# Three first loads made one: input rows, context rows and first weight from one tile, with new engine orders

## The diff under test

The rows and the transposed context of stream 0 become columns of the tile w0, ahead of the biases and the first weight, and one transfer ("front") fills these 1,030 columns. The tensor w0 is now made for each core. The tiles of stream 0 are views of it, and the steps that waited for rows, context or first weight wait for the one transfer. The tensors x and ctxT hold stream 1 alone. WARM goes from 11 to 15 ahead of ("0 zT", 0) and from 7 to 1 ahead of ("0 ref", 0). Steps change places in the lists of all four engines; the first five of TensorE stay. No step is added or removed.

```diff
@@ -50,11 +50,12 @@
 EARLY_ROWS = WIDTH + EXPERTS + 2 * N_SEL
 CONST_NAMES = [("ident", P), ("even", 1), ("odd", 1), ("even_q", 1), ("odd_q", 1), ("quarter", HPG), ("key", P), ("falling", EXPERTS),
                ("cos_q", ROPE), ("sin_q", ROPE), ("cos_kT", P), ("sin_kT", P), ("cos_f", RD), ("sin_f", RD)]
-W0_NAMES = [("b_fc", KB), ("b_q", KB), ("b_k", KB), ("fc", KB * WIDTH), ("q", KB * WIDTH), ("k", KB * WIDTH),
+W0_NAMES = [("context", WIDTH), ("rows", WIDTH), ("b_fc", KB), ("b_q", KB), ("b_k", KB), ("fc", KB * WIDTH), ("q", KB * WIDTH), ("k", KB * WIDTH),
             ("v", KB * WIDTH)]
 SELW = N_SEL * SEL + N_SEL * LORA + N_SEL
 FIRST = P + 4
-AT_FC, AT_Q, AT_K, AT_V = (slice(0, 3 * KB + KB * WIDTH), *(slice(3 * KB + i * KB * WIDTH, 3 * KB + (i + 1) * KB * WIDTH) for i in (1, 2, 3)))
+BIASES = 2 * WIDTH + 3 * KB
+AT_FRONT, AT_Q, AT_K, AT_V = (slice(0 if i == 0 else BIASES + i * KB * WIDTH, BIASES + (i + 1) * KB * WIDTH) for i in range(4))
 W0F_NAMES = [("sel", KB * SELW), ("debias", KB * N_SEL), ("lift", WIDTH)]
 W1_NAMES = [("kvcv", KB * 2 * KVC), ("dq", KB * QC)]
 W1K_NAMES = [("kvcT", KB * P), ("kr", 2 * ROPE)]
@@ -89,18 +90,18 @@
     ('0 zT', 0), ('0 ref', 0), ('0 sup', 0), ('0 k', 0), ('0 q', 0), ('0 sup', 1), ('0 s', 0), ('0 ref rows', 0),
     ('0 zT', 1), ('0 v', 0), ('0 k', 1), ('0 ref', 1), ('0 t', 0, 0), ('0 v', 1), ('0 q', 1), ('0 t', 0, 1),
     ('0 s', 1), ('0 av', 0, 0), ('1 kv', 0), ('prep c sel',), ('0 ao', 0, 0), ('0 t', 1, 0), ('prep query',),
-    ('0f zT', 0), ('prep sel',), ('0f sel', 0), ('0 t', 1, 1), ('prep kr',), ('0 av', 1, 0), ('0 ref rows', 1),
-    ('1 k', 0), ('0 ao', 1, 0), ('0f onehot', 0), ('prep c dq',), ('0f mod', 0), ('1 zT', 0), ('1 kv', 1),
+    ('prep sel',), ('0f zT', 0), ('0 t', 1, 1), ('0f sel', 0), ('prep kr',), ('0 av', 1, 0), ('0 ref rows', 1),
+    ('1 k', 0), ('0f onehot', 0), ('0 ao', 1, 0), ('prep c dq',), ('0f mod', 0), ('1 kv', 1), ('1 zT', 0),
     ('1 qc', 0), ('0f zT', 1), ('1 r', 0), ('1 k', 1), ('0f sel', 1), ('1 q', 0, 0), ('prep sums',), ('1 q', 0, 1),
-    ('0f onehot', 1), ('ctx mean', 0), ('0f mod', 1), ('prep out', 0), ('1 zT', 1), ('1 qc', 1), ('1 r', 1),
-    ('1 qT', 0, 0), ('1 q', 1, 0), ('1 qT', 0, 1), ('1 q', 1, 1), ('1 s', 0, 0), ('ctx mean', 1), ('1 qT', 1, 0),
-    ('prep c in',), ('1 s', 0, 1), ('1 qT', 1, 1), ('prep out', 1), ('1 s', 1, 0), ('1 t', 0, 0), ('1 s', 1, 1),
-    ('1 t', 0, 1), ('prep 2T',), ('1 av', 0, 0), ('1 av', 0, 1), ('1 out', 0, 0), ('1 out', 0, 1), ('1 t', 1, 0),
-    ('1f zT', 0), ('1 t', 1, 1), ('1f kq', 0), ('1 av', 1, 0), ('1f rows', 0), ('1 av', 1, 1), ('1 out', 1, 0),
-    ('1f qk', 0), ('1 out', 1, 1), ('1f s', 0), ('1f zT', 1), ('1f kq', 1), ('1f rows', 1), ('1f t', 0, 0),
+    ('0f onehot', 1), ('ctx mean', 0), ('0f mod', 1), ('prep out', 0), ('1 zT', 1), ('1 qT', 0, 0), ('1 qc', 1),
+    ('1 r', 1), ('prep c in',), ('1 q', 1, 0), ('1 qT', 0, 1), ('1 q', 1, 1), ('1 s', 0, 0), ('ctx mean', 1),
+    ('1 qT', 1, 0), ('1 s', 0, 1), ('1 qT', 1, 1), ('prep out', 1), ('1 s', 1, 0), ('1 t', 0, 0), ('1 s', 1, 1),
+    ('1 t', 0, 1), ('1 av', 0, 0), ('1 av', 0, 1), ('1 out', 0, 0), ('1 out', 0, 1), ('1 t', 1, 0), ('1f zT', 0),
+    ('1 t', 1, 1), ('1f kq', 0), ('1 av', 1, 0), ('1f rows', 0), ('1 av', 1, 1), ('1 out', 1, 0), ('1f qk', 0),
+    ('1 out', 1, 1), ('1f s', 0), ('1f zT', 1), ('1f kq', 1), ('prep 2T',), ('1f rows', 1), ('1f t', 0, 0),
     ('1f t', 0, 1), ('1f qk', 1), ('1f av', 0, 0), ('1f s', 1), ('1f ao', 0, 0), ('prep c fc',), ('1f o', 0),
     ('1f t', 1, 0), ('1f out', 0), ('1f t', 1, 1), ('1f h', 0), ('1f av', 1, 0), ('1f router', 0), ('1f ao', 1, 0),
-    ('1f gu', 0, 0), ('1f o', 1), ('prep c q',), ('1f out', 1), ('1f gu', 0, 1), ('1f h', 1), ('1f m', 0, 0),
+    ('1f gu', 0, 0), ('1f o', 1), ('1f out', 1), ('1f gu', 0, 1), ('1f h', 1), ('prep c q',), ('1f m', 0, 0),
     ('1f router', 1), ('1f gu', 1, 0), ('1f gu', 1, 1), ('1f m', 0, 1), ('1f moe', 0, 0), ('1f m', 1, 0),
     ('1f moe', 0, 1), ('1f m', 1, 1), ('2 zT', 0), ('1f moe', 1, 0), ('2 s', 0, 0), ('1f moe', 1, 1), ('2 t', 0, 0),
     ('2 av', 0, 0), ('2 zT', 1), ('2 s', 1, 0), ('2f zT', 0), ('3 k', 0), ('2f out', 0), ('2 t', 1, 0), ('3 zT', 0),
@@ -114,20 +115,20 @@
 
 
 DVE_ORDER = [
-    ('0 ask', 0), ('0 z', 0), ('0 ask', 1), ('0 k', 0), ('0 z', 1), ('0 s', 0, 0), ('0 s', 0, 1), ('0 k', 1),
-    ('0 s', 1, 0), ('0 s', 1, 1), ('0 ao', 0, 0), ('0f ask', 0), ('prep c sel',), ('prep 2',), ('0f z', 0),
+    ('0 ask', 0), ('0 z', 0), ('0 ask', 1), ('0 z', 1), ('0 k', 0), ('0 s', 0, 0), ('0 s', 0, 1), ('0 k', 1),
+    ('0 s', 1, 0), ('0 s', 1, 1), ('prep c sel',), ('0 ao', 0, 0), ('0f ask', 0), ('prep 2',), ('0f z', 0),
     ('0f gate', 0), ('0f pick', 0), ('1 k', 0), ('0 ao', 1, 0), ('prep c dq',), ('1 ask', 0), ('0f ask', 1),
     ('1 qc', 0), ('prep ln',), ('0f z', 1), ('0f gate', 1), ('1 k', 1), ('0f pick', 1), ('1 q', 0, 0),
-    ('prep sums',), ('ctx mean', 0), ('1 ask', 1), ('1 q', 0, 1), ('1 qc', 1), ('prep 3', 0), ('1 q', 1, 0),
-    ('1 q', 1, 1), ('1 s', 0, 0), ('ctx mean', 1), ('prep c in',), ('1 s', 0, 1), ('1 p', 0, 0), ('1 p', 0, 1),
...
@@ -137,17 +138,17 @@
 ACT_ORDER = [
     ('0 zT', 0), ('0 sup', 0), ('0 ref', 0), ('0 q', 0), ('0 sup', 1), ('0 ref rows', 0), ('0 zT', 1), ('0 v', 0),
     ('0 ref', 1), ('0 t', 0, 0), ('0 s', 0, 1), ('0 q', 1), ('0 v', 1), ('0 t', 0, 1), ('0 av', 0, 0), ('1 kv', 0),
-    ('prep 2',), ('0 t', 1, 0), ('0 s', 1, 1), ('0f zT', 0), ('prep query',), ('prep sel',), ('0 t', 1, 1),
-    ('prep kr',), ('0f gate', 0), ('0 av', 1, 0), ('0 ref rows', 1), ('1 k', 0), ('0f y', 0), ('0f onehot', 0),
-    ('1 zT', 0), ('1 kv', 1), ('0f zT', 1), ('1 r', 0), ('prep sums',), ('1 k', 1), ('0f gate', 1), ('1 q', 0, 0),
-    ('0f y', 1), ('0f onehot', 1), ('1 q', 0, 1), ('1 zT', 1), ('1 r', 1), ('prep out', 0), ('1 qT', 0, 0),
+    ('prep 2',), ('0 t', 1, 0), ('0 s', 1, 1), ('0f zT', 0), ('prep sel',), ('0 t', 1, 1), ('prep kr',),
+    ('0f gate', 0), ('0 av', 1, 0), ('prep query',), ('1 k', 0), ('0 ref rows', 1), ('0f y', 0), ('0f onehot', 0),
+    ('1 kv', 1), ('1 zT', 0), ('0f zT', 1), ('1 r', 0), ('prep sums',), ('1 k', 1), ('0f gate', 1), ('1 q', 0, 0),
+    ('1 q', 0, 1), ('0f y', 1), ('0f onehot', 1), ('1 zT', 1), ('1 qT', 0, 0), ('1 r', 1), ('prep out', 0),
     ('1 q', 1, 0), ('1 qT', 0, 1), ('1 q', 1, 1), ('1 qT', 1, 0), ('1 s', 0, 0), ('1 qT', 1, 1), ('1 s', 0, 1),
-    ('prep out', 1), ('1 t', 0, 0), ('1 s', 1, 0), ('1 t', 0, 1), ('prep 2T',), ('1 av', 0, 0), ('1 av', 0, 1),
...
@@ -157,14 +158,14 @@
 
 
 POOL_ORDER = [
-    ('0 ask', 0), ('0 ask', 1), ('0 z', 1), ('prep sel',), ('0 z', 0), ('0 ref rows', 0), ('0f ask', 0),
-    ('0 ref rows', 1), ('1 ask', 0), ('0f ask', 1), ('ctx mean', 0), ('prep c in',), ('1 ask', 1), ('ctx mean', 1),
+    ('0 ask', 0), ('0 ask', 1), ('prep sel',), ('0 z', 0), ('0 ref rows', 0), ('0f ask', 0), ('0 z', 1),
+    ('0 ref rows', 1), ('1 ask', 0), ('ctx mean', 0), ('0f ask', 1), ('1 ask', 1), ('prep c in',), ('ctx mean', 1),
     ('masks', 0), ('masks', 1), ('1 p', 0, 0), ('1 p', 0, 1), ('1 p', 1, 0), ('1 p', 1, 1), ('1f ask', 0),
...
@@ -195,7 +196,7 @@
 
 
 
-WARM = {('0 zT', 0): 11, ('0 ref', 0): 7, ('0 k', 0): 3, ('0 v', 1): 1, ('1 zT', 0): 2, ('0f mod', 1): 1,
+WARM = {('0 zT', 0): 15, ('0 ref', 0): 1, ('0 k', 0): 3, ('0 v', 1): 1, ('1 zT', 0): 2, ('0f mod', 1): 1,
         ('1 qc', 1): 1, ('1f kq', 1): 1, ('2 s', 1, 0): 1, ('3 s', 0, 0): 2, ('3 s', 1, 0): 2, ('3f zT', 1): 1}
 
 
@@ -273,8 +274,9 @@
         ones, minus_half = sb("ones", P), sb("minus_half", 2)
 
 
-        x_in, x, z, zT = (sb_each(n, WIDTH) for n in ("x_in", "x", "z", "zT"))
-        cx, cxT = sb_each("cx", WIDTH + 2), sb_each("cxT", WIDTH)
+        x_in = [W0["rows"], sb("x_in1", WIDTH)]
+        x, z, zT = (sb_each(n, WIDTH) for n in ("x", "z", "zT"))
+        cx, cxT = sb_each("cx", WIDTH + 2), [W0["context"], sb("cxT1", WIDTH)]
         tA, tB = (sb_each(n, WIDTH) for n in ("tA", "tB"))
         hres, headsT, cxT_mid = tA, tA, x_in
         big = sb_each("big", 2048)
@@ -314,8 +316,9 @@
             ring.emptied = [sem(f"{name}_emptied{i}") for i in range(len(ring.banks))]
 
         loaded = {n: sem(f"{n}_loaded") for n in
-                  ["first", "fc", "k0", "q0", "v0", "w0f", "w1", "w1k", "w1q", "w1o", "w1f", "wm", "w2f", "w3", "w3f", "const", "causal", "rows", "late_rows", "qr"]}
-        x_loaded, cx_loaded, cxT_loaded = (sem_each(f"{n}_loaded") for n in ("x", "cx", "cxT"))
+                  ["first", "front", "k0", "q0", "v0", "w0f", "w1", "w1k", "w1q", "w1o", "w1f", "wm", "w2f", "w3", "w3f", "const", "causal", "rows", "late_rows", "qr"]}
+        cx_loaded = sem_each("cx_loaded")
+        x_loaded, cxT_loaded = ([loaded["front"], sem(f"{n}_loaded1")] for n in ("x", "cxT"))
         masks_loaded = sem("masks_loaded")
         x_stored = sem("x_stored")
         ones_ready = sem("ones_ready")
@@ -430,13 +433,10 @@
 
         @block.sync
         def _(sp):
```

(30 more changed lines are left out.)

## What the kernel has to compute

```python
def _L0_xattn_ref(ref_feat, sup_feat, W_fc, b_fc, W_q, b_q, W_k, b_k, W_v, b_v):
    sup = relu(sup_feat @ W_fc.T + b_fc)
    ref = relu(ref_feat @ W_fc.T + b_fc)
    q = (ref @ W_q.T + b_q).reshape(bs, N1, 16, 16)
    k = (sup @ W_k.T + b_k).reshape(bs, -1, 16, 16)
    p = softmax(einsum('bqhd,bkhd->bhqk', q, k) * (1.0 / sqrt(16)), axis=-1)
    out_h = einsum('bhqk,bkf->bhqf', p, sup)
    attn = einsum('bhqf,hjf->bqhj', out_h, W_v.reshape(16, 16, 256)).reshape(bs, N1, 256) + b_v
    return ref + attn
...
x = x + _L0_xattn_ref(_layernorm(x), ctx_2048, ...)
x = x + _L0_ffn_ref(_layernorm(x), ...)
x = x + _L1_xattn_ref(...)      # then _L1_ffn_ref, _L2_xattn_ref, _L2_ffn_ref, _L3_xattn_ref, _L3_ffn_ref
```

## Baseline

| | |
|---|---|
| time, median of 3 runs | 184.27 us (183.96 to 184.38) |
| profiled execution, its own time | 184.15 us |
| span of its slowest core (core 4) | 182.4 us; the cores 181.5 to 182.4 us |
| granted TensorE clock, mean | 0.999 to 1.000 of full speed on every core |
| busy: TensorE / VectorE / ScalarE / GpSimd | 167.2 (92%) / 121.1 (66%) / 91.5 (50%) / 65.8 us (36%) |
| chain that ended last, by engine | TensorE 49%, VectorE 29%, GpSimd 9%, issue 4%, DMA 4%, ScalarE 3% |
| HBM read over the span | 14.08 MB |

### Its profile

The page is one execution under the profiler, slowest core; times in us unless marked ns, Lnnn a source line. Parts: engine busy times, 40 slices in busy tenths (PEclk is TensorE's granted clock), DMA queues, the critical chain, the costliest instruction groups (busy, mean ns, idle before and its releaser), DMA issues.

```text
span 182.4 us, 3840 instructions; the slowest of 8 cores (181.5 to 182.4 us)
## 1 busy us (share of the span) xinstructions
PE 167.2 (92%) x1292; PEld 126.9 (70%) x1292; DVE 121.1 (66%) x546; ACT 91.5 (50%) x233; POOL 65.8 (36%) x101
## 2 busy tenths in 40 slices
PE   7899899999789999999978799899988989998994
PEld 7798779866455979676765575446867657685892
DVE  1047368898998899952493749669546797772631
ACT  3033978738335599956346452242326263675320
POOL 5016001113049956270190940200113498881200
PEclk9999999999999999999999999999999999999999
DMA  7899999849991000000000000000000000000001
GB/s 88 228 248 316 224 321 293 343 48 239 335 374 49 5 2 0 4 0 0 0 0 4 4 0 4 0 0 0 0 0 0 5 0 0 4 2 4 0 4 58
DMA packets 5891, 14.59 MB, mean 80 GB/s; under 512 B 2288, under 2 KB 4080, under 8 KB 5360
## 3 DMA queue, kind: packets, MB, share of 16 engines
q1 hardware_dynamic: 5728, 14.28, 28.0%
q10 hardware_dynamic: 144, 0.07, 0.1%
HBM read 14.08 MB, written 0.26 MB: 79 GB/s over the span
## 4 chain that ended last, share of the span: by engine, by line
PE 49%; DVE 29%; POOL 9%; issue 4%; DMA 4%; ACT 3%; SPq 0%; DVEq 0%; ACTq 0%
PE general_psum L1181 10%; DVE prob_rows L857 6%; POOL prob_rows L565 6%; PE general_psum L1188 5%; PE score_psum L1196 4%; DMA w<-in_w 4%; PE general_psum L1617 4%; PE general_psum L1471 3%; PE general_psum L1196 3%; PE score_psum L1645 2%; PE score_psum L1412 2%; PE general_psum L1658 2%; POOL prob_rows L573 2%; PE score_psum L1532 2%; PE general_psum L1551 2%
## 5 line engine op out<-in xcount | busy, mean ns | idle before, releaser
L495 POOL TENSOR_TENSOR rstd<-var_eps,minus_half 128x1 f32<-128x1 f32 (+1 forms) x18 | 10.3, 576 | 73.8 <-DVE var_eps L809 73.8
L1181 PE MATMUL general_psum<-const,prob_rows 128*128 128x128 f32 x194 | 26.7, 277 | 1.8 <-POOL prob_rows L565 1.6
L565 POOL TENSOR_TENSOR prob_rows<-prob_rows,peak 128x512 f32<-128x512 f32 x24 | 24.3, 1041 | 7.1 <-DVE peak L857 7.1
L1181 PEld LDWEIGHTS general_psum<-const,prob_rows 128*128 128x128 f32 x194 | 21.5, 141 | 6.6 <-POOL prob_rows L565 4.8
L690 ACT ACTIVATE probs<-general_psum 128x512 f32<-128x512 f32 x28 | 15.5, 598 | 5.1 <-PE general_psum L1181 4.7
L857 DVE CUSTOM_DVE_ANT_0 prob_rows<-score_psum,mask 128x128 f32<-128x128 f32 x64 | 13.8, 287 | 2.8 <-PE score_psum L1412 2.6
L1196 PE MATMUL score_psum<-wm,zT 128*128 128x512 f32 x32 | 14.3, 595 | 0.0
L597 ACT ACTIVATE zT<-general_psum 128x256 f32<-128x256 f32 x16 | 6.1, 383 | 15.9 <-PE general_psum L1181 15.7
L597 ACT ACTIVATE big<-general_psum 128x512 f32<-128x512 f32 x16 | 9.1, 596 | 5.8 <-PE general_psum L1181 5.5
L674 ACT ACTIVATE prob_rows<-prob_rows,peak 128x128 f32<-128x128 f32 x34 | 10.6, 392 | 2.5 <-DVE peak L857 2.4
L1205 PE MATMUL general_psum<-ones 128*128 128x128 f32 x56 | 10.0, 329 | 1.9 <-POOL ones L480 1.0
(11 more groups left out here) (271 smaller groups left out, 374.5 us busy)
## 6 DMA issues: line engine op xcount, KB each, us to landing
wm<-in_wm SPq DMA_DIRECT2D x1, 3072.0 KB, 31.8
w1o<-in_w1o SPq DMA_DIRECT2D x1, 2560.0 KB, 15.0
w1q<-in_w1q SPq DMA_DIRECT2D x1, 1280.0 KB, 13.2
w3f<-in_w3f SPq DMA_DIRECT2D x1, 1280.0 KB, 17.0
w<-in_w SPq DMA_DIRECT2D x3, 256.0 KB, 7.0
w<-in_w SPq DMA_DIRECT2D x1, 768.0 KB, 24.1
w1f<-in_w1f SPq DMA_DIRECT2D x1, 714.0 KB, 16.3
w_query<-in_qr SPq DMA_DIRECT2D x1, 384.0 KB, 15.5
```

The source lines that it names most:

```text
L565: G.tensor_tensor(part, part, spread(top[:, a * 4:a * 4 + 4], P), ALU.subtract).then_inc(rows_lowered[s], 1)
L1181: ins = T.transpose(bank[:, b * P:b * P + P], source[:, b * P:b * P + P], ident)
```

## Timing with the edit

Change in run time: +1.5%.

The changed kernel takes 186.73 us (median of 4 runs, 186.56 to 187.68) against 184.20 us of before: a ratio of 1.0147, 95% interval 1.0132 to 1.0162. It is 1.5% slower. The profiled execution took 186.84 us, with a span of 185.1 us on its slowest core, core 2. In this document the medians and ratios leave out one execution of an experiment, of 189.58 us, in which all four cores of one half of the chip showed a clock of 0.97.

The account below looks back on a forecast made before the run. It took the first loads and a short chain behind them as the bound where the change acts: 184.27 + 1.2 (late start) - 0.4 (fewer issues, new orders) = 185.1 us, with 183.3 to 186.7 holding it 8 times in 10.

Parts of the forecast that it names:

- the start term: At the first real product on TensorE: start moves from 8.24 to 9.4 us, 1.2 us later.
- the granted clock: TensorE's clock around the first products: the prediction gave it no term in its sum.
- the normalisation, hidden until now, would stand behind the landing: Start of stream 0: the 3.23 us from landed rows to copied transpose would follow the joined transfer's landing.
- the joined transfer would land at about 6.2 us and delay the start by 1.2 us: First load: 581 KB with constants reached at about 6.2 us, first product at 9.4; break-even landing 5.0 us.
- fewer issues and the new orders give back some 0.4 us: Two fewer issues ahead of the second stream's rows, and the new orders, may give back some 0.4 us.
- a late start passes on to the end: Rest of the kernel: same work, TensorE busy nearly throughout, so a late start reaches the end.
- The strongest way to the other side: First load lands before 4.8 us, weight's wait disappears, orders save 0.8 us: about 183.4 us; chance of faster 0.36.

## Review

### Why the prediction was wrong

The predicted direction was right, at a chance of only 0.49, and the size was not: 185.1 us was forecast, 0.8 us over before, with 186.7 as the upper bound, and 186.73 us was measured, 2.5 us over before. The steps that failed are the start term, put at 1.2 us where the slowest core showed 1.86, and the granted clock, put at nothing where it cost 1.45 us.

The main cause of the outcome is that the first rows arrive with the large transfer. With the rows alone given back their own small transfer, issued first, and everything else of the change kept, the kernel took 183.61 us instead of 186.73. Coming late, the rows cost twice: on the slowest core of the profile the first product started 1.86 us later (10.10 against 8.24), and TensorE, idle meanwhile, ran most of its first sixteen matmuls with the weight at half clock, for another 1.45 us. The new engine orders gave back 0.64 us. The weight itself was not late: its transfer ended at 7.06 us on that core, against 8.11 on the slowest core of before. What costs is that the rows' chain of some 3 us, which had run beside the weight's transfer, now stands behind it.

Point by point:

- **That the normalisation, hidden until now, would stand behind the landing: right.** It was put at 3.23 us from landed rows to copied transpose. After the change the first product starts 3.02 us after the rows (7.08 to 10.10 on core 2, 5.75 to 8.77 on core 4). The forecast's 3.23 us, read off before, held a little waiting behind warming products: there the normalised rows were ready at 5.12 us and their transpose began at 5.51.
- **That the joined transfer would land at about 6.2 us and delay the start by 1.2 us: right for the middle core, wrong for the one that counts.** The estimate mixed KB of 1,024 bytes with rates in units of 1,000, which moves it by less than 0.1 us. The eight cores had their rows at 4.61, 5.37, 5.56, 5.75, 6.53, 6.64, 6.82 and 7.08 us. The mean of the middle two is 6.14, but the time is that of the slowest core. Before, the first product came between 7.40 and 8.24 us on the eight cores; afterwards between 8.27 and 10.10. So the start term was 1.9 us, not 1.2. The spread was in the rows' landing before too, at 3.11 to 3.83 us, but much smaller, and there it was hidden. The Trainium skill says in DMA: Bandwidth & Descriptors, "Why a DMA increments its semaphore by 16 and not by 1", that only the full count of 16 tells that all data have landed. By that rule the small rows wait for the last part of the weight beside them, and the trace agrees: the transfer ends at 7.06 us and the statistics start at 7.08, instead of 3.14 before.
- **The granted clock: left out of the sum, and the step that failed most.** The forecast counted late products, but not what TensorE does while it waits. With 15 warming products it was done at 7.48 us on core 2 and had nothing until 9.12. Then, between 10 and 11 us, the clock fell to half, and the way from the first product to the first scores took 7.20 instead of 5.75 us. With 22 warming products ahead of the transpose instead of 15 the profiled cores kept their clock and the kernel took 185.80 us. Every execution of the changed kernel had two to four cores that lost clock, and one is enough to set the time. The Trainium skill, TensorE: Matmul & The Clock Gate, Part 1, gives 1.2 GHz as the clock of an idle array and 2.4 GHz as that of a busy one; the two levels of that core, 0.50 and 1.00 of full speed, agree. The 0.50 stands in windows in which TensorE was busy again (11 to 13 us), and the idle stretch before them still reads 1.00.
- **That fewer issues and the new orders give back some 0.4 us: right in sign, a little low.** The orders alone give 0.64 us: 161.41 us from the first scores to the last products before the change, 160.77 after it. With only the old orders put back into the changed kernel, this part of the span took 161.40 us. The fewer issues gave nothing that showed: with the context in its own transfer again, one issue more, the kernel took 183.66 us against 183.61.
- **That a late start passes on to the end: right.** Core 2 was 3.31 us late at the first scores and 2.67 us at the last products, and the orders explain all the difference.
- **The strongest way to the other side, one transfer landing before 4.8 us with no wait for the weight: the early landing came on a single core.** Core 3 had its rows at 4.61 us and started its first product at 8.27, no sooner than before (7.92 on that core), since the transpose stood behind fifteen warming products until 7.35 us. That the joining of large loads helps found no support: with the rows in their own transfer and the context joined to the weight or apart, the kernel took 183.61 and 183.66 us. The Trainium skill, DMA: Bandwidth & Descriptors, "Rules for kernel authors", advises to coalesce many small transfers into one and puts the overhead-bound ones under 64 KB; these three were 128, 128 and 259 KB, and joining them gained nothing here.

With the start term and the clock as measured in the profiled execution, the sum is 184.27 + 1.86 + 1.45 - 0.64 = 186.94 us, 0.1 us from that execution (186.84) and 0.2 us from the median.

### What to carry to other kernels

Join transfers only where their data are needed at the same moment: a small input that starts a chain of its own should keep its own transfer and its place ahead of the large one. When a load on the critical path gets later, price the idle stretch of TensorE as well, since the products behind it may run at half clock, and take the latest of all cores for the landing, not the mean. A tuned order list should be tried apart from the change that it comes with: here the orders were worth 0.6 us and the one load that came with them cost 3.1 (186.73 against 183.61).

### What the runs showed of the hardware that was not expected

**The same idle stretch cost the clock on one core and not on another.** In the profile of the changed kernel core 7 was idle for 2.35 us ahead of the transpose and stayed at 1.000, as did core 1 with 1.84 us and core 0 with 1.35 us, while core 2 fell after 1.64 us and core 5 after 2.13 us. With the old orders put back a core fell after 1.35 us. Which core pays was not foreseeable from the length of the gap in any of these runs. In these two profiles it went by when the rows landed: the five cores with their rows at 6.73 us or later fell, and the eleven with theirs at 6.64 us or earlier did not. With 22 warming products, two cores with rows at 6.85 and 7.64 us kept the clock. Sixteen cores in two executions are few, and no run tested why.

**The warming products ran at two speeds that the clock's column didn't show.** A warming product is two matmuls in the profile. On core 4 of before the first 22 matmuls took 4.66 us and the next 14 took 1.73 us, 0.21 and 0.12 us each, with a granted clock of 1.00 in every window of that time; the window from 4 to 5 us held 6 matmuls and the one from 5 to 6 us held 11. The Trainium skill, TensorE: Matmul & The Clock Gate, Part 1, says that throttled is the default state and activity releases it, which fits these durations better than the column. The moment seems to differ by core: the 30 warming matmuls of the changed kernel took 5.21 us on core 7 and 6.50 us on core 3. So a granted clock of 1.00 ahead of the first real product doesn't show that TensorE ran at full speed there.

```profile
1.01 4.66 PE L1205 MATMUL general_psum<-ones 128*128 128x128 f32 x22 [1.01 <-POOL ones L480]
...
5.72 1.73 PE L1205 MATMUL general_psum<-ones 128*128 128x128 f32 x14
```

```profile
4.00:5.00 1.00, 1.00 (x6) 1.00 (x6) 0.29 (x1) 0.00 (x0) 0.55 (x1) 1.00 0.11 15
```
